# Four transformer-like stages on one core: the next super-chunk's first layer moved among the down units, act blocks split beside down, LoRA A gathered straight to SBUF

**Profiler page.** One profiled execution on the slowest core, in us unless ns is written; L12 is line 12 of the kernel. 1 busy time (PEld: TensorE's weight loads), 2 busy tenths in 40 slices (PEclk: granted clock), 3 DMA queues, 4 the chain that ended last, 5 costly groups with the idle time before them and its releaser, 6 DMA issues.

```text
span 1816.9 us, 27570 instructions
## 1 busy us (share of the span) xinstructions
PE 1712.1 (94%) x8832; PEld 1466.9 (81%) x8832; DVE 1067.0 (59%) x1562; ACT 646.4 (36%) x988; POOL 179.6 (10%) x306
## 2 busy tenths in 40 slices
PE   5589999999988999998799999999979999999998
PEld 5578888888876888887688888888867888879997
DVE  3676666666655854525866666666642442338887
ACT  3333333333332432214433333333342242226665
POOL 4434000000010000020000000000025100003330
PEclk8799999999998999999899999999989999999999
DMA  9776333333345375364533333433254564457754
GB/s 310 270 239 207 96 106 111 97 92 94 97 137 157 115 247 174 113 220 150 149 95 92 92 98 102 118 98 92 69 185 129 180 205 120 147 205 232 241 185 186
DMA packets 127915, 274.91 MB, mean 151 GB/s; under 512 B 24951, under 2 KB 36183, under 8 KB 127607
## 3 DMA queue, kind: packets, MB, share of 16 engines
q1 hardware_dynamic: 115782, 250.86, 44.3%
q0 software_dynamic: 10608, 22.26, 3.8%
q10 hardware_dynamic: 1472, 1.11, 0.2%
HBM read 230.36 MB, written 67.40 MB: 164 GB/s over the span
## 4 chain that ended last, share of the span: by engine, by line
PE 83%; DMA 5%; DVE 5%; ACT 3%; issue 2%; SPq 1%; DVEq 0%; ACTq 0%; POOL 0%; POOLq 0%
PE ps L1126 41%; PE ps L1210 25%; PE ps L1299 5%; PE ps L1136 4%; DMA ast<-act_dram 3%; PE ps L1296 3%; DVE wlo L1529 1%; PE ps L1327 1%; ACT whi L822 1%; DMA raw<-agu_of_batches 1%; DMA raw<-in_wr 1%; PE ps L1227 1%; PE ps L1224 1%; PE ps L1056 1%; PE ps L1312 1%
## 5 line engine op out<-in xcount | busy, mean ns | idle before, releaser
L822 ACT ACTIVATE whq<-rq 128x512 fp32r<-128x512 f32 x294 | 184.4, 630 | 518.2 <-PE ps L1126 417.7
L1598 DVE TENSOR_TENSOR wlq<-rq,whq 128x512 fp32r<-128x512 f32 x294 | 201.6, 687 | 225.3 <-ACT whq L822 225.3
L1210 PE MATMUL ps<-act_hi,whi 128*128 128x512 f32 x672 | 268.2, 399 | 29.4 <-ACT g L892 14.0
L1529 DVE TENSOR_TENSOR wlo<-raw,whi 128x1536 fp32r<-128x1536 f32 (+2 forms) x84 | 127.8, 1529 | 267.3 <-ACT whi L822 267.1
L1210 PE MATMUL ps<-act_lo,whi 128*128 128x512 f32 x672 | 266.0, 396 | 0.0
L1210 PE MATMUL ps<-act_hi,wlo 128*128 128x512 f32 x672 | 265.6, 395 | 0.0
L822 ACT ACTIVATE whi<-raw 128x1536 fp32r<-128x1536 f32 (+3 forms) x96 | 115.8, 1215 | 401.5 <-PE ps L1210 314.8
L1126 PE MATMUL ps<-b_hi,whq 128*128 128x512 f32 x504 | 200.2, 397 | 14.6 <-DVE u L1608 9.6
L1126 PE MATMUL ps<-b_lo,whq 128*128 128x512 f32 x504 | 199.7, 396 | 0.0
L1126 PE MATMUL ps<-b_hi,wlq 128*128 128x512 f32 x504 | 198.5, 394 | 0.0
L1126 PE MATMUL ps<-t_hi,whq 128*128 128x512 f32 x504 | 196.6, 390 | 0.0
(11 more groups left out here) (257 smaller groups left out, 2916.2 us busy)
## 6 DMA issues: line engine op xcount, KB each, us to landing
raw<-in_wd SPq DMA_DIRECT2D x176, 256.0 KB, 3.3
rtoep<-k_dram SPq DMA_DIRECT2D x64, 512.0 KB, 4.6
rq<-in_wq SPq DMA_DIRECT2D x42, 768.0 KB, 7.3
lraw<-bgu_of_batches SPq DMA_DIRECT2D x84, 256.0 KB, 7.3
act_dram<-c SPq DMA_DIRECT2D x84, 256.0 KB, 2.0
ast<-act_dram SPq DMA_DIRECT2D x84, 256.0 KB, 4.6
rq<-in_wq SPq DMA_DIRECT2D x42, 256.0 KB, 4.4
bgu_of_batches<-in_bgu POOLq DMA_DIRECT2D x30, 352.0 KB, 6.5
```

The lines of the kernel that those rows point to most:

```text
L822: return act.activation(dst, src, ACT.Copy)
L1210: ins = pe.matmul(ps[:, g * 4 + h, :], wt[i][:, kk * 4 + h, :], a[k][:, :], start=k == 0 and n_ == 0, stop=False)
L1529: ins = tt(w_low, r, f32(w_high), ALU.subtract)
L1598: tt(wlq[o][:, :, :], rq[par][:, o, :, :], f32(whq[o][:, :, :]), ALU.subtract).then_inc(w_lo, 1)
```

**Starting point.**

| | us |
|---|---|
| median of three runs | 1820.57 |
| lowest, highest | 1817.93, 1822.89 |
| the profiled execution | 1818.38 |
| its span | 1816.9 |
| TensorE busy | 1712.1 (94%) |
| VectorE busy | 1067.0 (59%) |
| ScalarE busy | 646.4 (36%) |
| GpSimd busy | 179.6 (10%) |

**Computes.**

```python
x = x + einsum('bct,bcd->bdt', x, W0[cond])                 # a 64x64 matrix per batch
gate = x @ Wg.T + lora(x, A_gate, B_gate)                   # 1024 -> 2752, rank 16, an adapter per batch
up   = x @ Wu.T + lora(x, A_up, B_up)
act  = silu(gate) * up
x = x + (act @ Wd.T + lora(act, A_down, B_down))            # 2752 -> 1024
x = x + mask * (causal_convolution(x, K) + x * D)           # K of length 1024 per channel
x = x + einsum('bct,bcd->bdt', x, W3[subj]) + bias[subj]
```

**Modification.**

- The first layer of super-chunk 1 leaves start(1). It is cut into 16 units of 4 matmuls, and four of these follow each of M11 to M14 of down(1) on TensorE; their evictions and low parts stand behind the unit splits of the places p = 16, 17, 18 of down(1) and at the head of start(1). Its weights (`wbd[1]`) get their own place and are gathered by POOL right after pass 20. x comes in eight pieces of 512 KB, all issued at p = 13.
- In `gate_up_last` only act blocks 0 to 8 are split (`ACT_FIRST`); blocks 9 to 21 are split beside down at p = 0 to 4, three at a place. SP loads blocks 0 to 6, M0, 7, 8, stores block 20, loads M1, 9, 10, stores, loads 11.
- LoRA A: no table in DRAM; each unit LA0 to LA3 is loaded by four DMAs of 128 KB whose source is read from the adapter numbers.
- The residual of super-chunk 0 is added in place in a ring of five tiles, and stored from there; x1out is gone.
- Start(0): first-layer weights of the first four pairs by SP and ScalarE's queue, with one semaphore and one identity add for each pair; the four x0 stores behind LA3 and the rest block; operands of pass 0 ahead of the rest's LoRA load, those of pass 1 only after T3's low part.

```diff
+ACT_FIRST = 9
 def act_prep_after(c, p):
+            if c % 2 == 0 and p < 5:
+                return range(ACT_FIRST + 3 * p, min(ACT_FIRST + 3 * p + 3, FB))
             if c % 2 == 0 and p >= G1 + 2:
...
 def load_lora_a(s, j):
                 unit_free(n)
-                w = HB * 2 * KB * RANK
-                load(n, [(flat(n % 2, a, b), agu_of[s, :, j * w + a:j * w + b])
-                         for a, b in ((0, w // 2), (w // 2, 3 * w // 4), (3 * w // 4, w))])
+                w = 2 * KB * RANK
+                for b in range(HB):
+                    at = s * 2 * CB + j * HB + b
+                    k = sp.value_load(ids[0:1, 1, at:at + 1], min_val=0, max_val=NLORA - 1)
+                    sp.dma_start(flat(n % 2, b * w, (b + 1) * w), agu[k]).then_inc(raw_in[n % 2], 16)
...
 def store_residual(r):                                   # SP
                 if r < 2 * KB:
                     sp.wait_ge(res_done, r + 1)
+                    sp.dma_start(x1_dram[r // KB, :, r % KB, :],
+                                 xr[:, xr_slot(r), :]).then_inc(x1_stored[xr_slot(r)], 16)
+                    if 1 <= r < 2 * KB - 4:
+                        load_residual(r + 4)
...
 def start(s):                                            # SP
                 if s == 0:
+                    gather_w0_0()
+                    load_lora_a(0, 0)
+                    load_x(4)
+                    load_lora_a(0, 1)
+                    for q in (5, 6):
+                        load_x(q)
+                    gather_b_0()
+                    load_x(7)
+                    load_lora_a(0, 2)
+                    load_lora_a(0, 3)
+                    load_rest(0)
+                    sp.wait_ge(l0_hi, 8)
+                    for o in (B11, B21):
+                        store_x0(0, o)
+                    sp.wait_ge(l0_hi, 16)
+                    for o in (B12, B22):
+                        store_x0(0, o)
+                    load_operands(0, 0, 0)
+                    load_rest_lora(0)
                 else:
+                    sp.wait_ge(l0_done, 32)
+                    load_operands(1, 0, 0)
+                    load_lora_a(1, 2)
+                    for r in (12, 13):
+                        store_residual(r)
+                    load_lora_a(1, 3)
+                    sp.wait_ge(l0_hi, 32)
+                    store_x0(1, B21)
+                    load_rest(1)
+                    for r in (14, 15):
+                        store_residual(r)
+                    load_rest_lora(1)
+                sp.wait_ge(t_ready, 10 * s + 8)
                 if s == 1:
                     sp.wait_ge(l_lo, FULL)
                 load_lora(s, 0)
+                sp.wait_ge(t_lo, 4 * s + 3)
                 load_operands(s, 1, 1)
...
 def gate_up_last(s):                                     # SP
-                for k in range(9):
+                for k in range(7):
                     load_act(c, k)
                 sp.wait_ge(prod, fg * 7 + 3)
                 load_down_unit(c, 0)
-                for k in range(9, 15):
+                for k in range(7, ACT_FIRST):
                     load_act(c, k)
                 store_act(c, FULL - 1, fg)
-                load_act(c, 15)
                 sp.wait_ge(prod, fg * 7 + 6)
                 load_down_unit(c, 1)
-                for k in range(16, 19):
+                for k in range(ACT_FIRST, ACT_FIRST + 2):
                     load_act(c, k)
                 store_act(c + 1, FULL - 1, fg)
-                for k in range(19, FB):
-                    load_act(c, k)
+                load_act(c, ACT_FIRST + 2)
...
 def down(c):                                             # SP
+                    if c % 2 == 0 and p < 4:
+                        for k in act_prep_after(c, p + 1):
+                            load_act(c, k)
...
                     if c == 1 and p == 13:
                         sp.wait_ge(k_stored, 32)
+                        load_x_pieces()
+                    if c == 1 and p >= 16:
+                        sp.wait_ge(l0_hi, 16 + 4 * (p - 15))
+                        store_x0(1, (B11, B22, B12)[p - 16])
...
 def down(c):                                             # TensorE
+                    if c == 1 and 14 <= p < 18:
+                        for u in range(4 * (p - 14), 4 * (p - 14) + 4):
+                            l0(1, u)
...
 def down(c):                                             # ScalarE; VectorE has lo_x in the same place
+                    if c == 1 and p >= 16:
+                        evict_all(1, range(4 * (p - 16), 4 * (p - 16) + 4))
...
 def start(s):                                            # VectorE, s == 1
+                    lo(n, "LA0")
+                    lo_x(1, range(12, 16))
+                    sum_t(1, 1, t1, x32[B12], x32[B11])
+                    lo(n + 1, "LA1")
+                    residual(12)
+                    residual(13)
+                    lo(n + 2, "LA2")
+                    lora_t(1, 0)
+                    lo(n + 3, "LA3")
+                    lora_t(1, 1)
+                    residual(14)
+                    residual(15)
+                    lo(n + 4, "RM")
+                    lora_t(1, 2)
+                    sum_t(1, 2, x32[B11], x32[B22], t1)
+                    lo(n + 5, "RL")
+                    lora_t(1, 3)
+                    sum_t(1, 3, x32[B12], x32[B22], x32[B12])
...
 def gate_up_last(s):                                     # VectorE
-                lo_acts(8)
+                lo_acts(8, ACT_FIRST)
                 sum_c22(fg)
                 lo(du(c, 0), DO[0])
                 sum_c21(fg)
                 act_21(fg)
-                lo_acts(12)
                 sum_c12(s, fg)
+                lo(du(c, 1), DO[1])
                 act_22(fg)
-                lo_acts(16)
-                dve.wait_ge(lora_done, fg * 4 + 4)
-                lo(du(c, 1), DO[1])
-                for k in (20, 21):
-                    lo_act(c, k)
```

More of the change, by code:

```diff
@@ L36 @@
 HT = TOK // 2
-XR = 6
 assert REST * 2 == P and HB * RANK * 2 == P and TOK == 512
@@ L716, in _ @@
             assert made[0] == CONSTS_MASK
-            with pool.Fori(CP, SCP) as n:
-                for g in range(2):
-                    gather_w(wbd, n, n, g, 0, w0, w0_in)
             for grp in range(4):
@@ L935, in start @@
                 hi_operand(F0(s), 0, 5)
+                if s == 1:
+                    for i in range(5):
+                        act.wait_ge(x1_stored[i], STORES[i])
                 for part in range(2):
```

413 lines of the change are left out of this document (200 added, 213 removed).

**Effect.** New time over old: 0.9895, so faster.

The changed kernel took 1802.42 us (median of four runs, 1799.51 to 1805.42), the kernel before, run beside it, 1821.73 us (1817.93 to 1824.62). The ratio is 0.9895, with a 95% interval of 0.9869 to 0.9922: faster by 1.1%. The forecast was 1778 us with a range of 1760 to 1795. The sign was right, the time was not: 19 us of the 42.7 came. The profiled execution of the changed kernel took 1799.51 us, its span is 1798.0.

The account below looks back on a forecast made before the run. The prediction took TensorE, busy 94% of the span, as the bound, with 125 us lost in two starts and two ends. Gains 9.6 + 7.8 + 11.3 + 14 = 42.7 us gave 1775.7, as a median 1778; range 1760 to 1795.

Parts of the forecast that it names:

- Start(0): Span start through pass 0 of the first gate-and-up loop: gain 14 us, bounded by 0 and 21.
- End(0): From the last gate-and-up matmul to down unit M2's end, first super-chunk: M2 ends at 574.5, before 584.1; gain 9.6 us.
- M3 is ready at 578.0 and wanted at 577.7: First super-chunk's down: blocks 15 to 21 have enough cover, so M3 comes almost when TensorE wants it.
- End(1): The same end in the second super-chunk: it ends at 1375.4 against 1383.2, gain 7.8 us.
- The moved first layer and start(1): First layer among M11 to M14 without waits; pass 1 of the second loop starts at 907.4, before 918.70; gain 11.3 us.
- each quarter (1.9 us): Down of the second super-chunk: each quarter of the moved first layer takes TensorE 1.9 us, so M15 ends at 837.8.
- it is 62, which I take: First start: the rest's LoRA load lands at 62 us, from some 20 MB moved at two rates; pass 0 at 72.
- The wait inside pass 0 [...] stays: Second start: TensorE's 4.46 us wait for VectorE's u in pass 0 remains, its order being the same behind it.
- Rival A: First start: the rest's LoRA load lands behind the stores at 75, 13 us later; gain only 3, total 1789; chance 0.17.
- if start(0) waits for something that is no load: Sign of being wrong: the first start is held by something other than a load.
- Rival D: Moving the first layer does nothing, its quarters waiting for evictions or x: 24 us back, 1802; chance 0.07.
- Rival C: Act blocks beside down starve TensorE, deciding from 14 us a ring turn; 1830 at 15 us, slower than before; chance 0.03.

Follow-up runs that it names:

- e3: The changed kernel with the S4D pieces of the first chunk's down each one unit later; 1797.8 us, ratio 0.9870 to the kernel before.
- e7: The changed kernel with GpSimd's two identity additions waiting for later residuals, out of both loop ends; 1797.1 us, ratio 0.9860 to the kernel before.
- e13: The changed kernel with M1's load moved ahead of the store of act_21 on SP's queue; 1790.4 us, ratio 0.9839 to the kernel before.
- e2: The changed kernel with act blocks, down units and stores of each loop's last pass in the old order; 1808.0 us, ratio 0.9940 to the kernel before.
- e1: The changed kernel with the first layer of the second super-chunk back behind M15; 1809.4 us, ratio 0.9935 to the kernel before.
- e5: The changed kernel with the four loads of LoRA A unit 1 issued by ScalarE instead of SP; 1798.3 us, ratio 0.9869 to the kernel before.
- e6: The changed kernel with GpSimd's gathers of down held until the LoRA products of pass 0; 1797.4 us, ratio 0.9850 to the kernel before.
- e14: The changed kernel with the second half of the rest's act made in the tile's upper 64 partitions; 1793.2 us, ratio 0.9862 to the kernel before.
- e10: The changed kernel with VectorE's fourth LoRA t group ahead of the two sums awaiting x0 stores; 1805.9 us, ratio 0.9895 to the kernel before.

**Why the prediction was wrong, and where it was right.**

**End(0), forecast 9.6, measured -0.6.** Up to M2 the steps hold in the main: a new wait of the seventh product (forecast 3 us, measured 2.31), M0 straight behind it. That M2 ends 35.88 us after the last gate-and-up matmul, as the forecast's 36, is luck in part: the forecast's 35.8 counts from where that matmul ended before the change, and the new wait moves it. Counted from the start of pass 20, M2 ends 59.6 us behind it; the forecast had 57.5, the kernel before 67.2. So 7.6 of the 9.6 us were there at M2. The step that failed is "M3 is ready at 578.0 and wanted at 577.7". It left out what stands on VectorE between the low parts of blocks 18 to 20 and M3's: the 6.4 us S4D piece (e3: M3's wait is gone and the end 7.4 us shorter without it there), and the stretching of those low parts from 2.0 to 4.1 us by GpSimd's addition, which the change itself had moved there (e7). Before, M3 did not wait with the same piece ahead of it; that the piece would need a cover of its own once act blocks stood beside it was not looked for. The intermediate numbers were a little off too: the forecast had no wait at M1 and 4 us at M2, measured 2.5 and 6.5. It named the chain (M1's load waits for act_21, M2's for act_22) but not that the first link is needless. e13 showed that.

**End(1), forecast 7.8, measured 6.6** for the loop and this end together, 6.9 by e2. Right, within the scatter of this stretch; no S4D piece stands there.

**The moved first layer and start(1), forecast 11.3, measured 6.6.** The mechanism was right: no quarter waits, pass 1 comes 67.6 us behind M15 (forecast 70; pass 0 4 us earlier than forecast, the way through it 2 us longer). The step that failed is an arithmetic one, "each quarter (1.9 us)": the row that the forecast itself rests on has 3.73 us for it. So M15's end was set 7.2 us too early (four times 3.73 less the 7.7 it allowed), and 11.3 should have read 4.1. From AD1 to M15's end there are 14.4 us more than before, where the forecast had 7.7. The measured 6.6 are then better than forecast, and e1 puts 3.5 to 4.3 of them down to the move.

**Start(0), forecast 14, measured 4.9 in one pair, some 3 against the mean.** That the rest's LoRA load is what counts was right, and so were the 10 us from its landing to pass 0: forecast 62 to 72.0, measured 68.86 to 79.13. Three steps failed. First, the size of the term: "it is 62, which I take". The load landed 6.9 us later. The trace counts 307 GB/s over these 68.9 us, 21.2 MB and not 20 (before, 20.8 MB at 68.2 us, also counted as 20), and 321 GB/s behind the first 3 us where the forecast's two rates come to 339. Nor is it bytes alone: the load's three issues went out only at 52.4 to 55.0, behind SP's other issues, and moving four of those away brought it 6 us forward (e5); moving GpSimd's gathers away brought 4 (e6). Second, the x0 stores were no term of the sum. They landed at 63.0, and with VectorE's 15.5 us behind them pass 0 would have been at 78.6 even with the load in at 62. That way could be read from the kernel before; the forecast did not lay it end to end. Third, "The wait inside pass 0 [...] stays", said of start(1), with a charge of 2 us for operands in start(0): it grew by 3.0 us there and 2.4 in start(1). The operands of pass 1, which the change holds back until T3's low part, now go out just ahead of the first rt store, which takes 6.7 us, and ScalarE, with its copy of the first product behind it, stands for it (e14). The forecast asked only when the operands come, not what they delay. Of the 9.1 us that are missing, 6.9 lie at the load, 0.3 on the way to pass 0 and 2 inside it; the stores would have taken most of the first had the load been in time.

Rival A, the load behind the stores, named the right transfer and had the right size for start(0) (3 us); the load landed at 68.9, between the forecast's 62 and this rival's 75. One of the forecast's own signs of being wrong was "if start(0) waits for something that is no load": VectorE waits 9.88 us for stores there, and ScalarE 12.59 us for another.

Rival D gave the time that came (1802) by a mechanism that did not occur. Rival C did not occur either: the turns of the ring beside down began 7.0 and 6.4 us apart on SP (549.40, 556.36 and 562.74), far from 14.

**What to carry to other kernels.**

When a change brings an engine's queue forward, list everything that stands in that engine's program order between the last thing awaited and the next thing wanted, small unrelated pieces included, and add it up; here 6.4 us of another computation took the gain of an end, and a chain of sums 15.5 us long stood half a microsecond behind the load that the forecast watched. A store that waits for results, placed ahead of a load that waits for nothing, delays a whole chain: look for such pairs first, since moving one line costs nothing. Where two waits end together, an edit that moves both shows neither; shorten one alone, as e10 does. And look at one stretch in several profiles before putting a number on it: identical code differed by 5 us in start(0) and by 8 in the rest.

**What the runs showed of the hardware that was not expected.**

GpSimd's additions and the VectorE operations beside them did not overlap here: the one that starts later stands until the other has ended. A 1.76 us low part took 4.82 us beside an addition of 5.31 us, two of them 7.22 us beside one of 4.55, three low parts 4.11 instead of 2.04 beside one of 2.70. In fifteen of the sixteen profiles from the changed kernel on, a low part of this size starts during the last layer's addition, and each ends 1.6 us behind the addition's end. Beside the changed kernel's two additions ScalarE's operations (1.49 and 0.63 us) and TensorE's matmuls (0.39 us) kept their lengths. The Trainium skill's page "SBUF — State Buffer", section "Who interferes with whom", says just this: a VectorE instruction with both inputs in SBUF and a GpSimd instruction that reads SBUF share a port pair that one of them holds for its whole length. The trace agrees, and the rule, had it been applied to the moved addition (2.41 us alone, in the kernel before), would have given the 2 us.

A store of 128 KB took 6.7 us behind SP's operands and 7.17 us on ScalarE's own queue beside them, so a queue of its own bought nothing against 1 MB in flight. And a unit of 36 matmuls took 8.3 to 8.5 us when it ran straight on, either that or 10.1 after waits of 2 to 3 us, and 9.9 to 11.3 us after waits of 3.5 to 7 us; the granted clock over 535.73 to 571.61 was 0.90. A wait so cost up to 3 us more than its own length.
